# Shift weights taken in groups of 512 columns, two Q/K tiles accumulated group by group, means moved between stages

**Profile.** One profiled execution on the slowest core, in us unless ns is written; L12 is line 12 of the kernel. 1 busy time (PEld: TensorE's weight loads), 2 busy tenths in 40 slices (PEclk: granted clock), 3 DMA queues, 4 the chain that ended last, 5 costly groups with the idle time before them and its releaser, 6 DMA issues.

```text
span 3299.2 us, 48253 instructions; the slowest of 8 cores (3262.6 to 3299.2 us)
## 1 busy us (share of the span) xinstructions
PE 3071.5 (93%) x18884; PEld 1778.7 (54%) x19068; DVE 1805.1 (55%) x1812; ACT 1322.9 (40%) x1238; POOL 152.9 (5%) x224
## 2 busy tenths in 40 slices
PE   6899999999899898699998899999999998989999
PEld 3234444444688777454443444444444443878888
DVE  4753232323132225654666876576666687988851
ACT  2343232323356553356776555554554502011100
POOL 0000000000000000000001110001001010000000
PEclk9889999999999899899999999999999999999999
DMA  9879597979999995658998888779979873775854
GB/s 315 264 250 304 184 309 230 305 235 304 266 279 307 290 285 177 194 204 291 312 317 279 302 258 285 261 233 302 297 250 297 257 271 102 262 240 197 275 179 145
DMA packets 192576, 850.70 MB, mean 258 GB/s; under 512 B 16480, under 2 KB 73824, under 8 KB 110816
## 3 DMA queue, kind: packets, MB, share of 16 engines
q1 hardware_dynamic: 97552, 680.06, 65.0%
q10 hardware_dynamic: 70800, 83.63, 9.0%
q0 software_dynamic: 24000, 83.90, 6.7%
HBM read 746.87 MB, written 100.66 MB: 257 GB/s over the span
## 4 chain that ended last, share of the span: by engine, by line
PE 64%; DMA 17%; DVE 7%; DVEq 4%; ACT 4%; issue 3%; ACTq 1%; SPq 0%; POOL 0%; POOLq 0%
PE PS L1158 20%; PE PS L1355 20%; PE PS L1417 7%; PE PS L1315 5%; PE PS L1198 4%; DMA AR<-wuP 4%; DMA AR<-wP 3%; PE PS L1365 3%; DMA AR<-kscr 2%; DMA AR<-wgP 2%; DMA AR<-wmP 2%; PE PS L1124 2%; DMA AR<-wdP 1%; DVEq L2016 1%; ACT AR L992 1%
## 5 line engine op out<-in xcount | busy, mean ns | idle before, releaser
L1355 PE MATMUL PS<-AR 128*128 128x512 bf16 x4010 | 903.2, 382 | 10.9 <-ACT AR L959 4.6
L1355 PEld LDWEIGHTS PS<-AR 128*128 128x128 bf16 (+1 forms) x4096 | 403.0, 98 | 539.0 <-issue 91.4
L1158 PE MATMUL PS<-AR 128*128 128x512 bf16 x3008 | 672.1, 383 | 16.1 <-ACT AR L864 9.1
L790 ACT ACTIVATE AR<-AR 128x2048 f32<-128x2048 f32 x192 | 379.4, 1979 | 388.2 <-DMA AR<-wgP 236.3
L1158 PEld LDWEIGHTS PS<-AR 128*128 128x128 bf16 x3072 | 302.5, 99 | 384.3 <-issue 28.7
L1417 PE MATMUL PS<-AR 128*128 128x256 bf16 x4096 | 462.9, 277 | 29.0 <-DVE AR L1942 16.9
L1516 DVE TENSOR_TENSOR AR<-AR 128x2048 bf16<-128x2048 f32 x80 | 184.9, 2313 | 535.1 <-ACT AR L785 534.9
L1417 PEld LDWEIGHTS PS<-AR 128*128 128x128 fp8e4 x4096 | 405.8, 99 | 85.5 <-issue 33.5
L992 ACT ACTIVATE AR<-AR,ppt 128x2048 int16<-128x2048 f32 x192 | 377.5, 1991 | 86.8 <-DMA AR<-wgP 39.9
L1198 PE MATMUL PS<-AR 128*128 128x256 bf16 x3072 | 353.8, 278 | 1.6 <-DVE AR L1516 1.6
L1315 PE MATMUL PS<-AR 128*128 128x512 bf16 x1502 | 336.6, 382 | 7.4 <-ACT AR L959 5.6
(11 more groups left out here) (170 smaller groups left out, 2207.5 us busy)
## 6 DMA issues: line engine op xcount, KB each, us to landing
AR<-wgP SPq DMA_DIRECT2D x128, 1024.0 KB, 10.1
AR<-wuP SPq DMA_DIRECT2D x128, 1024.0 KB, 11.3
AR<-wdP SPq DMA_DIRECT2D x128, 1024.0 KB, 10.2
AR<-wmP SPq DMA_DIRECT2D x96, 1024.0 KB, 11.5
AR<-wP SPq DMA_DIRECT2D x80, 1024.0 KB, 10.7
AR<-tD SPq DMA_DIRECT2D x64, 1024.0 KB, 6.1
AR<-uscr ACTq DMA_DIRECT2D x12, 2048.0 KB, 23.2
tD<-AR POOLq DMA_DIRECT2D x64, 256.0 KB, 9.5
```

What stands on the lines that cost most here:

```text
L790: s_.activation(sl, sl, AF.Abs, accum_out=redp[:, m:m + 1]).then_inc(mean_done, 1)
L1158: mm = t.matmul(bank, wt[:, ci * 128:(ci + 1) * 128], HH[:, half, q, ci, :], start=(k == 0), stop=(k == 47))
L1355: mm = t.matmul(bank[:, :], w[:, ci * 128:(ci + 1) * 128], H2Q[h][:, ci * 512:(ci + 1) * 512], start=(ci == 0), stop=(ci == 15))
```

**Starting point.**

| what | value |
|---|---|
| median of 3 runs | 3287.8 us |
| the profiled execution: its own time, its span | 3300.79 us, 3299.2 us |
| TensorE busy | 3071.5 us (93%) |
| VectorE, ScalarE busy | 1805.1 us (55%), 1322.9 us (40%) |
| DMA, mean over the span | 258 GB/s |
| 160 to 180 us: TensorE busy, granted clock, DMA share | 9.54 us, 0.50, 0.09 |
| 260 to 1000 us (Q/K stage and the start of the value stage): TensorE busy, DMA share | 722.78 us of 740, 0.88 |
| 1050 to 1100 us (value stage): TensorE busy, DMA share | 33.95 us of 50, 1.01 |
| 1330 to 1350 us (attention output): TensorE busy, granted clock, DMA share | 5.04 us of 20, 0.59, 0.95 |
| one mean (ScalarE, 128x2048) | 1979 ns |
| one weight tile: high half (ScalarE), low half (VectorE) | 1940 ns, 2313 ns |

**Reference program.**

```python
mod = (silu(c) @ wmod).reshape(1, 6, 1, -1)      # c: 1x2048, wmod: 2048 x 6*2048
sa, ca, ga, sb, cb, gb = (mod[:, i] for i in range(6))   # sa: shift, ca: scale
h = layernorm(x) * (1 + ca) + sa                 # x: 8192 x 2048
q, k, v = h @ Wq.T, h @ Wk.T, h @ Wv.T           # 2048 x 2048 each
x = x + ga * differential_attention(q, k, v)     # attention over the heads of a token, then Wo
h = layernorm(x) * (1 + cb) + sb
# three weights of 2048 x 8192, made ternary with mean(abs(w)) over the whole weight
x = x + gb * ffn(h, w_gate, w_up, w_down)
```

**Patch.** The 16 rows of shift weights are laid out anew on the host: four tiles now hold 512 columns of the shift for all 2048 input features: one group, a quarter of the shift vector (four chunks of h). Each group goes through TensorE (`gemv_rows`), ScalarE (`CROW`), TensorE (`shift_turn`) and VectorE (`group_final`), and its four chunks of h are then written. Weight tile 0 is loaded behind G19 and tile 1 behind G23, and their four accumulations (two tiles by two halves, one bank each) run in parts of 12 matmuls per group of chunks (`proj_part`) between the groups of rows. `PACC` and `CROW` move to other places, off those of weight tiles 0 and 1. One more mean is taken every fourth Q/K tile (8 in all), the value stage takes 2 per block instead of 2 and 3 in turn (60 instead of 74), and 6 are taken between the slots 14 to 19 of the attention output. There, slots 12 and 13 now stand ahead of the high halves of weight tiles 48 and 49 in ScalarE's and VectorE's programs.

```diff
...
-    PACC = arena(160, 2048)
-    CROW = arena(168, 2048)[0:1, :]
+    PACC = arena(192, 2048)
+    CROW = [arena(192, 512)[0:1, :], arena(194, 512)[0:1, :]]
...
-    ring_order = [("G", i) for i in range(32)] + [("W", 0), ("W", 1)]
+    ring_order = [("G", i) for i in range(20)] + [("W", 0)]
+    ring_order += [("G", i) for i in range(20, 24)] + [("W", 1)]
+    ring_order += [("G", i) for i in range(24, 32)]
     nm = 0
     for s in range(32):
         ring_order.append(("W", s + 2))
...
+        if s % 4 == 3:
+            ring_order.append(("M", nm))
+            nm += 1
+    VB_MEANS = [2 if b < 28 else 1 for b in range(32)]
     for b in range(32):
...
     ring_order += [("W", 48), ("W", 49)]
+    for j in range(6):
+        ring_order.append(("M", nm))
+        nm += 1
...
-            elif w == 0:
-                s_.wait_ge(mvsum_done, 1)
-            elif w == 1:
-                s_.wait_ge(mvsum_done, 2)
-            else:
+            elif w >= 2:
                 s_.wait_ge(hlo_done, 16)
...
-        for ci in range(16):
-            xc = X[:, ci * 1024:(ci + 1) * 1024]
-            s_.wait_ge(xn_done, ci + 1)
-            s_.activation(xc, xc, AF.Copy, scale=mvec[:, 16 + ci:17 + ci]).then_inc(xs_done, 1)
-        w_hi(0)
-        s_.wait_ge(gemvp_done, 16)
-        s_.activation(CROW[:, 0:1024], PS[0:1, 2048:3072], AF.Copy).then_inc(crow_a, 1)
-        s_.wait_ge(mv_ready, 2)
-        for ci in range(16):
-            s_.wait_ge(xs_done, ci + 1)
-            s_.activation(HH[:, :, 0, ci, :],
-                          X[:, ci * 1024:(ci + 1) * 1024].rearrange("p (h t) -> p h t", h=2),
-                          AF.Identity, bias=mvec[:, ci:ci + 1], scale=1.0).then_inc(hhi_done, 1)
-        w_hi(1)
+        for g in range(4):
+            for ci in range(4 * g, 4 * g + 4):
+                xc = X[:, ci * 1024:(ci + 1) * 1024]
+                s_.wait_ge(xn_done, ci + 1)
+                s_.activation(xc, xc, AF.Copy, scale=mvec[:, 16 + ci:17 + ci]).then_inc(xs_done, 1)
+            s_.wait_ge(gemvp_done, 4 * g + 4)
+            s_.wait_ge(mvsum_done, max(1, g))
+            s_.activation(CROW[g % 2], pbk[4 + g % 2][0:1, :], AF.Copy).then_inc(crow_a, 1)
+            if g < 2:
+                w_hi(g)
+            s_.wait_ge(mv_ready, g + 2)
+            for ci in range(4 * g, 4 * g + 4):
+                s_.wait_ge(xs_done, ci + 1)
+                s_.activation(HH[:, :, 0, ci, :],
+                              X[:, ci * 1024:(ci + 1) * 1024].rearrange("p (h t) -> p h t", h=2),
+                              AF.Identity, bias=mvec[:, ci:ci + 1], scale=1.0).then_inc(hhi_done, 1)
...
         v_evict(31)
         v_spill(31)
+        av_slot(12)
         w_hi(48)
         for d in range(3):
             s_.wait_ge(vs_done[d], 16 * (11 if d < 2 else 10))
         vg_load(8)
+        av_slot(13)
...
-        for j in range(NAVIN, AVX):
+        for j in range(NAVIN + 2, AVX):
             av_slot(j)
+            if j < 20:
+                mean(m)
+                m += 1
...
+        def scale_sum():
+            t.wait_ge(gemv_done, 16)
             for jb in range(16):
-                mm = t.matmul(pbk[1][:, jb:jb + 1], CROW[:, jb * 128:(jb + 1) * 128],
+                mm = t.matmul(pbk[6][:, jb:jb + 1], PACC[:, jb * 128:(jb + 1) * 128],
+                              ones128[:, 0:1], start=True, stop=True)
+            mm.then_inc(mvsum_done, 1)
+
+        def gemv_rows(g):
+            if g >= 2:
+                t.wait_ge(crow_a, g - 1)
+            for q in range(4):
+                ring_wait(t, "G", 16 + 4 * g + q)
+                w = ring_slot("G", 16 + 4 * g + q)
+                for x in range(4):
+                    ci = 4 * q + x
+                    mm = t.matmul(pbk[4 + g % 2][0:1, :], cfm[:, ci:ci + 1],
+                                  w[:, x * 512:(x + 1) * 512], start=(ci == 0), stop=(ci == 15))
+                mm.then_inc(gemvp_done, 1)
+
+        def shift_turn(g):
+            t.wait_ge(crow_a, g + 1)
+            for jb in range(4):
+                mm = t.matmul(pbk[7][:, 4 * g + jb:4 * g + jb + 1],
+                              CROW[g % 2][:, jb * 128:(jb + 1) * 128],
                               ones128[0:1, 0:1], start=True, stop=True)
             mm.then_inc(mvsum_done, 1)
 
...
+        def proj_part(w, half, g):
+            bank = pbk[2 * w + half]
+            for x, (wt, q) in enumerate(((whi(w), 0), (wlo(w), 0), (whi(w), 1))):
+                for ci in range(4 * g, 4 * g + 4):
+                    if q == 0:
+                        t.wait_ge(hhi_done, ci + 1)
+                    else:
+                        t.wait_ge(hlo_done, ci + 1)
+                    mm = t.matmul(bank, wt[:, ci * 128:(ci + 1) * 128],
+                                  HH[:, half, q, ci, :],
+                                  start=(x == 0 and ci == 0), stop=(x == 2 and ci == 15))
+            return mm
+
+        gemv_rows(0)
+        shift_turn(0)
+        gemv_rows(1)
+        t.wait_ge(stat_read, 1)
+        t.wait_ge(wlo_done, 1)
+        for half in range(2):
+            proj_part(0, half, 0)
+        shift_turn(1)
+        gemv_rows(2)
+        for half in range(2):
+            proj_part(0, half, 1)
+        t.wait_ge(wlo_done, 2)
+        for half in range(2):
+            proj_part(1, half, 0)
+        shift_turn(2)
+        gemv_rows(3)
+        for half in range(2):
+            proj_part(0, half, 2)
+        for half in range(2):
+            proj_part(1, half, 1)
+        shift_turn(3)
+        for half in range(2):
+            proj_part(1, half, 2)
+        for w in range(2):
+            for half in range(2):
+                proj_part(w, half, 3).then_inc(proj_done, 1)
+
+        for s in range(2, 32):
             t.wait_ge(whi_done, s + 1)
             for half in range(2):
                 n = 2 * s + half
-                if n >= 4:
-                    t.wait_ge(projev_done, n - 3)
-                proj(s, half, pbk[n % 4], first=(n == 0)).then_inc(proj_done, 1)
+                t.wait_ge(projev_done, n - 3)
+                proj(s, half, pbk[n % 4]).then_inc(proj_done, 1)
...
+        def group_final(g):
+            v.wait_ge(mvsum_done, g + 2)
+            v.tensor_copy(mvec[:, 4 * g:4 * g + 4],
+                          pbk[7][:, 4 * g:4 * g + 4]).then_inc(mv_ready, 1)
...
-        for ci in range(16):
+        for ci in range(4):
...
+        for g in range(4):
+            if g < 3:
+                for ci in range(4 * g + 4, 4 * g + 8):
+                    xn(ci)
+            if g < 2:
+                w_lo(g)
+            group_final(g)
+            v.drain()
+            for ci in range(4 * g, 4 * g + 4):
+                v.wait_ge(hhi_done, ci + 1)
+                v.scalar_tensor_tensor(HH[:, :, 1, ci, :],
+                                       X[:, ci * 1024:(ci + 1) * 1024].rearrange(
+                                           "p (h t) -> p h t", h=2), mvec[:, ci:ci + 1],
+                                       HH[:, :, 0, ci, :], op0=ALU.add,
+                                       op1=ALU.subtract).then_inc(hlo_done, 1)
...
+        av_slot(12)
         w_lo(48)
+        av_slot(13)
         w_lo(49)
-        for j in range(NAVIN, AVX):
+        for j in range(NAVIN + 2, AVX):
             av_slot(j)
 
...
-    wmP = np.ascontiguousarray(
-        wmod.reshape(16, 128, 6, 2048).transpose(2, 0, 1, 3).reshape(96 * 128, 2048))
+    wm6 = wmod.reshape(16, 128, 6, 2048).transpose(2, 0, 1, 3)
+    shift = wm6[0].reshape(4, 4, 128, 4, 512).transpose(3, 0, 2, 1, 4)
+    wmP = np.concatenate([shift.reshape(16 * 128, 2048),
+                          wm6[1:6].reshape(80 * 128, 2048)], axis=0)
...
```

More of the change, by code:

```diff
@@ L267, in build_program @@
     crow_a = sem("crow_a")
-    crow_v = sem("crow_v")
     mvsum_done = sem("mvsum_done")
@@ L372, in build_program @@
             nm += 1
-    VB_MEANS = [(2, 3)[b % 2] if b < 28 else 1 for b in range(32)]
+        if s % 4 == 3:
+            ring_order.append(("M", nm))
+            nm += 1
+    VB_MEANS = [2 if b < 28 else 1 for b in range(32)]
     for b in range(32):
@@ L912, in act_prog @@
             if b == 1:
-                s_.wait_ge(mvsum_done, 6)
+                s_.wait_ge(mvsum_done, 9)
                 qk_load(0)
@@ L1107, in mv_sum @@
         def mv_sum(v, acc):
[L1108 to L1113, removed]
+            t.wait_ge(gemv_done, 16 * v)
+            t.wait_ge(mv_ready, v + 2)
             for jb in range(16):
-                mm = t.matmul(bank[:, jb:jb + 1], acc[:, jb * 128:(jb + 1) * 128],
+                mm = t.matmul(pbk[6 + v % 2][:, jb:jb + 1], acc[:, jb * 128:(jb + 1) * 128],
                               ones128[:, 0:1], start=True, stop=True)
             mm.then_inc(mvsum_done, 1)
[L1119 to L1130, removed]
-            for jb in range(16):
-                mm = t.matmul(pbk[1][:, jb:jb + 1], CROW[:, jb * 128:(jb + 1) * 128],
+        def scale_sum():
```

(25 more changed lines are left out.)

**Forecast.** TensorE was taken to set the end in all three stretches while waiting there for others. Gains of 7 + 12 + 4 = 23 us off 3287.8 gave 3265 us, 8 times in 10 between 3238 and 3291.

**After the run.** The kernel now needs 0.78% less time.

The kernel takes 0.9922 of the time of the kernel before (95% interval 0.9901 to 0.9943): applied to the 3287.8 us of the kernel before, that is 3262.2 us, 25.6 us less.

What follows compares the result with a forecast made beforehand.

Steps and rivals of the forecast that it cites:

- the start: From the shift rows to the third Q/K tile: products between the groups fill most of the hole, 7 us gained.
- the value stage: TensorE's waits for the K windows shrink as fourteen MB of weights for the means leave the stage: 12 us gained.
- the attention output: Behind the value stage: slot 12 runs earlier, against a value load's issue in slot 13 and six means: net 4 us gained.
- the 35 us wait for K: Value stage: TensorE waits 35.3 us in four waits; a third goes, as the ring still competes while a window loads.
- The third Q/K tile: End of the start: forecast to begin at 213 to 215 us instead of 221.44, after bank 0 is evicted.
- The hole of 20 us in the old start: Start: about 43 us of products between and behind the groups fill most of it; 7 us gained of some 20.
- The eight means added to the Q/K stage: Q/K stage: eight of the means moved there cost nothing, since that stage has DMA room.
- the price of the six means: Attention output: six means of 1.98 us in slots of 7.4 us, counted against the gain within the net 4 us.
- The new order of the slots: Attention output: slot 12 runs at 1320 us instead of after the spill (8.15 us) and x-load issue (5.64 us).

**Why the prediction was right in its total and wrong in its terms.**

The forecast was 3265 us, in 3238 to 3291 us; measured were 3262.2 us. That the total came out is luck: three of its steps missed and the misses cancelled. Gains of 7, 12 and 4 us were forecast for the start, the value stage and the attention output, and 2.3, 29.9 and -4.5 us were measured.

**The main cause of the gain is that 14 MB of weight tiles, read only for their means, no longer pass through the DMA engines during the value stage.** The value stage took 455.6 us before and 425.7 us after. With the 14 means back in that stage it took 450.5 us; with only their transfers back, 447.8 us; with only ScalarE's 14 passes back, 420.0 us. For the kernel as a whole the move of the means is worth less, because it costs time behind the stage: with the 14 means back the kernel took 3261.9 us against 3251.7 us, so 10.2 of the 24.7 us between 3276.4 us (before) and 3251.7 us (after) are its net gain (medians of the span of a die). The attention windows Q and K of that stage come back from memory in loads that share the DMA engines with the ring of weight tiles. The issues of the kernel before in 860 to 1270 us, core 0 (KB each, median us from issue to landing):

```profile
AR<-qscr ACTq DMA_DIRECT2D x8, 1024.0 KB, 17.1
AR<-kscr ACTq DMA_DIRECT2D x8, 1024.0 KB, 30.7
```

and of the kernel after:

```profile
AR<-qscr ACTq DMA_DIRECT2D x8, 1024.0 KB, 12.9
AR<-kscr ACTq DMA_DIRECT2D x8, 1024.0 KB, 25.8
```

A K load lands 5 us sooner. On this core alone that doesn't tell the causes apart (27.5 us with only the transfers back, 27.1 us with only the passes back), but the median over the cores does: 30.7 us before and 26.2 us after, 27.9 us with only the transfers back and 25.8 us with only the passes back. Of the 29.9 us, 20 are TensorE's wait for K (34.9 to 14.8 us) and 8.5 its wait for the first values (8.5 us to none; 6.7 us with only the transfers back, none with only the passes back). K is issued by ScalarE and the ring by SyncE; the Trainium skill, "DMA: Bandwidth & Descriptors", section "Issuing engines are not separate DMA queues", says that DMAs run on the same 16 engines and interleave whichever engine began them. The trace agrees: the K loads took 27.9 us instead of 26.2 us when SyncE issued 14 more tiles in the stage.

**The value stage was under-sized.** This is the term that missed by most: 12 us were forecast and 29.9 measured. The forecast took a third of the 35 us wait for K, 12 us, because the ring would still compete while a window loads. It does, but 58% of the wait for K went, and the wait for the values (9.0 us on the profiled core) was not counted at all. In 860 to 1270 us the DMA share fell from 0.97 to 0.88: the forecast priced the traffic beside each window, and not that a stage whose DMA engines were full through and through would come out of that state. About 5 us of the stage are not explained: with the means back it took 450.5 us and not 455.6. They lie in the same two waits (29.5 and 4.7 us there, 34.9 and 8.5 us before), but what shortened them, the new start, the new order of the slots or chance, no run separates.

**The start was misread.** The third Q/K tile was forecast for 213 to 215 us and started at 214.5 us (median of the cores), and the last thing that it waited for was, as forecast, the eviction of bank 0 behind the copy of weight tile 3. But the time it was compared with, 221.44 us, was the start of a merged piece of 49 matmul records with 10.79 us to the next, not of a tile. A tile's half has 48 matmuls and takes 10.37 us (24 of them take 5.18 us in both kernels), and an eviction released by TensorE shows that the second tile had ended at 219.3 us. The gain at that point was therefore about 5 us and not 7. The Trainium skill, "TensorE: Matmul & The Clock Gate", section "Back-to-back issue gap", has a formula that gives 215.8 ns between matmuls of 512 columns at full clock, and states about 131 ns for a sustained stream of pairs of weight load and matmul. The streams here are such pairs, and 5.18 us for 24 agree with the first figure and not with the second; 50 of them make the 10.79 us of a piece.

The hole of 20 us in the old start was real, and most of it was filled: the second tile ended at 206.2 us (median of the cores) instead of 219.3, about 13 us earlier. The largest part of that went at once, as TensorE then waited 8.2 us for that eviction (6.4 us on core 0). It came back at the lower of its two clocks (0.50). The busy time of core 0 behind the wait (us, PE, PEld, DVE, ACT and POOL busy with counts, granted clock, DMA share, GB/s):

```profile
212.00:214.00 2.00, 2.00 (x6) 0.65 (x5) 1.91 (x2) 0.00 (x0) 0.00 (x0) 0.50 1.00 320
214.00:216.00 2.00, 2.00 (x11) 0.89 (x10) 0.90 (x1) 1.48 (x1) 0.00 (x0) 0.99 0.87 279
```

From 210.68 to about 214 us TensorE ran half as many matmuls as behind it, an estimated loss of 1.7 us from these rows; the kernel before had a granted clock of 1.00 from 210 to 230 us. At the first value matmul 2.3 us of gain were left, and with the start put back as it was, the kernel took 2.2 us more (3253.9 against 3251.7 us, medians of the span of a die). The eight means added to the Q/K stage cost nothing that shows: TensorE was busy for 629.77 of the 640 us from 260 to 900 us, 629.89 before.

**The attention output has the wrong sign.** It was forecast to gain 4 us: two slots ahead of the weight tiles, against six ScalarE passes of 1.98 us that would mostly fit into slots of 7.4 us. It lost 4.5 us (49.0 to 53.5). The step that failed is the price of the six means. With them moved into Wo the stretch took 47.5 us instead of 53.8 on the same cores, and the kernel 12 us less than after the change, about half of it in this stretch. The new order of the slots seems to be worth 6 us when the six means are elsewhere (43.1 us, with the 14 means back in the value stage) and nothing when they are there (54.8 us with the old order).

Two things were missed. The 7.4 us are the length of two slots, as ScalarE issues a value load in every second slot, so two means had to fit into them; the pair then took 8.00 us instead of 7.38 on core 0. And ScalarE's own issue of a value load, 7 us long while the x loads are in flight and 0.37 us otherwise, happened twice instead of once, which made one pair 13.33 us long. The forecast knew one such issue and did not ask what the means' own 6 MB would do to it. This is not the whole account: with the six means there and the old slot order, two cores had one long issue only, and the stretch still took 56.8 and 54.0 us. How the price divides between the passes and the 6 MB stays open.

**What to carry to other kernels.**

Work without a deadline that streams through the same DMA engines as loads with a deadline should be placed by the DMA share of each stretch, not by which compute engine has time: here the Q/K stage went from 0.86 to 0.90 and its eight more tiles cost nothing that shows, while the value stage lost 25 us between 0.88 and 0.97. Check the new place for an engine whose own DMA issues stand ahead of the compute that others wait for. Before a gap is priced, find the end of a tile from an instruction that waited for it, not from the edge of a merged piece of the chain. And when a forecast total comes out right, compare the stages one by one: here 30 us, 2 us and a loss of 4.5 us stood behind a forecast of 12, 7 and 4.

**What the runs showed of the hardware.**

An instruction with which ScalarE issues a DMA can hold it for long: 0.37 us otherwise, but 6.1 to 10.4 us on the cores 0 to 3 of the kernel after while the x loads of 4 MB issued from the same engine were in flight, with ScalarE's compute standing behind it (7.10 us idle). The K loads show that the landing time depends on other queues' traffic: on core 0, 30.7 us at a DMA share of 0.97 in the kernel before and 25.8 us at 0.88 in the kernel after, for the same 1 MB. After 6.4 us without a matmul TensorE came back at a granted clock of 0.50, and had 0.99 in the 2 us from 214 us on (core 0 of the kernel after).
